# A fused layer-norm, modulation and attention kernel: another order and division of the work in the ramp

## The diff under test

Loads: unit 0 of x leads ScalarE's queue, the modulation weights follow in two pieces (scale rows, shift rows), and the constants and unit 1 lead the other queue. VectorE takes the statistics of units 0 to 7 (with its own statistics instruction), the normalisations of units 0 to 3 and the query rotations of units 0 to 2. The low part of the weights is made in two pieces, and the key/value part is rounded straight from PSUM. ScalarE's statistics begin at unit 8. TensorE gets 4, 5 and 3 zero products between its first stages (and 11 for 9 at the start). The scores of unit 0 and all that belongs to step 0 move into the hand-written ramp, and the steps start at 1. Waits are counted anew for the stages that are now divided between two engines. The steps from 1 on have the order of before.

```diff
+FIRST_STATS, FIRST_NORMS, FIRST_Q_ROPES = 8, 4, 3
+FIRST_STEP = 1
-WARM = 9
+WARM = 11
 # sync
-            load(0, 0)
+            sp.dma_start(const_in_sb[:], consts).then_inc(const_in, 16)
+            load(1, 1)
             sp.dma_start(w_kv_sb[:], w_kv).then_inc(kv_in, 16)
-            sp.dma_start(w_qkv_sb[:, :, 0:DQ], w_q_t).then_inc(w_q_in, 16)
-            for u in range(1, LOAD_AHEAD):
+            sp.dma_start(w_q_sb[:], w_q_t).then_inc(w_q_in, 16)
+            for u in range(2, LOAD_AHEAD):
 # gpsimd
+            def first_rstd(u):
+                pool.wait_ge(first_veps_done, u + 1)
+                pool.tensor_tensor(rstd_sb[:, u:u + 1], veps_sb[:, u:u + 1], const_sb[:, 1:2], ALU.pow).then_inc(rstd_done, 1)
...
-            rstd(0, 0, 1)
-            rstd(1, 1, 1)
+            first_rstd(0)
+            first_rstd(1)
+            v_one_columns()
             shift(0, 0)
+            first_rstd(2)
             h_low(0, 0)
             shift(1, 1)
-            rstd(2, 2, 2)
-            k_rope(0, 0)
+            first_rstd(3)
             h_low(1, 1)
             shift(2, 2)
-            q_rope(0, 0)
+            k_rope(0, 0)
+            rstd(4, 4, 2)
             h_low(2, 2)
-            rstd(4, 4, 2)
             k_rope(1, 1)
             shift(3, 3)
-            q_rope(1, 1)
+            k_rope(2, 2)
             h_low(3, 3)
-            k_rope(2, 2)
+            shift(4, 4)
             rstd(6, 6, 2)
+            h_low(4, 4)
+            k_rope(3, 3)
             steps(pool, step)
 # vector
+            def w_kv_low():
+                dve.wait_ge(w_hi_done, 2)
+                dve.tensor_tensor(w_lo_sb[:, :, DQ:], pt_ps[:, 0:KT * 2 * GD].rearrange("p (k n) -> p k n", k=KT),
+                                  w_hi_sb[:, :, DQ:].bitcast(F32), ALU.subtract).then_inc(w_lo_done, 1)
+            def stats(u):
+                p = u % LOADS
+                dve.wait_ge(x_in[p], (16 // LOADS) * (u - p) + 16)
+                if u >= 2:
+                    dve.wait_ge(first_stats_done, u - 1)
+                dve.bn_stats(bn_sb[:, u % 2], of_unit(u)).then_inc(bn_done, 1)
+            def stats_sum(u):
+                dve.wait_ge(bn_done, u + 1)
+                dve.bn_aggr(mv_sb[:, u], bn_sb[:, u % 2]).then_inc(first_stats_done, 1)
+            def add_eps(u):
+                dve.wait_ge(first_stats_done, u + 1)
+                dve.tensor_scalar(veps_sb[:, u:u + 1], mv_sb[:, u, 1:2], EPS, None, ALU.add).then_inc(first_veps_done, 1)
+            def first_norm(u):
+                dve.wait_ge(rstd_done, u + 1)
+                if u >= 2:
+                    dve.wait_ge(xt_done, u - 1)
+                dve.tensor_scalar(xhat_sb[:, u % 2], of_unit(u), mv_sb[:, u, 0:1], rstd_sb[:, u:u + 1],
+                                  ALU.subtract, ALU.mult).then_inc(first_norm_done, 1)
+            def first_q_rope(u):   # q_rope's tensor_tensor, on VectorE
...
-            scale()
-            mod(0, 0)
-            w_qkv_low()
-            mod(1, 1)
-            k_turn(0, 0)
-            mod(2, 2)
-            mod(3, 3)
-            q_turn(0, 0)
-            k_turn(1, 1)
-            mod(4, 4)
+            stats(0); stats_sum(0); add_eps(0)
+            stats(1); stats_sum(1); add_eps(1)
+            first_norm(0); scale(); first_norm(1); stats(2)
+            w_q_low(); mod(0, 0)
+            stats_sum(2); add_eps(2); w_kv_low(); stats(3)
+            mod(1, 1); first_norm(2)
+            stats_sum(3); add_eps(3); stats(4)
+            mod(2, 2); stats_sum(4); stats(5)
+            first_norm(3); stats_sum(5); stats(6)
+            first_q_rope(0); mod(3, 3); q_turn(0, 0); k_turn(0, 0)
+            stats_sum(6); stats(7); first_q_rope(1); stats_sum(7)
+            q_turn(1, 1); k_turn(1, 1); mod(4, 4)
+            first_q_rope(2); row_max(0, 0); k_turn(2, 2)
+            mod(5, 5); subtract_max(0, 0)
             steps(dve, step)
 # scalar
-            act.dma_start(ada_sb[:], ada_t).then_inc(ada_in, 16)
-            act.dma_start(const_in_sb[:], consts).then_inc(const_in, 16)
+            act.dma_start(of_unit(0), x_units[0]).then_inc(x_in[0], 16)
+            act.dma_start(ada_sb[:, :, 0:B + D], ada_t[:, :, 0:B + D]).then_inc(scale_rows_in, 16)
+            act.dma_start(ada_sb[:, :, B + D:], ada_t[:, :, B + D:]).then_inc(shift_rows_in, 16)
...
-            mean(0, 0); variance(0, 0); mean(1, 1); variance(1, 1); norm(0, 0)
-            w_kv_out(); w_qkv_high(); shift_out(); norm(1, 1)
-            mean(2, 2); mean(3, 3); variance(2, 2); variance(3, 3)
-            h_high(0, 0); h_high(1, 1)
-            mean(4, 4); mean(5, 5); variance(4, 4)
-            qk_out(0, 0); v_blocks(0, 0); norm(2, 2); norm(3, 3); variance(5, 5)
-            qk_out(1, 1); v_blocks(1, 1); h_high(2, 2)
-            mean(6, 6); mean(7, 7); variance(6, 6); variance(7, 7); norm(4, 4)
-            qk_out(2, 2); v_blocks(2, 2); h_high(3, 3)
-            for u in range(8, VARIANCE):
-                mean(u, u); variance(u, u)
-            norm(5, 5); mean(VARIANCE, VARIANCE)
+            w_q_high(); shift_out(); w_kv_high()
+            h_high(0, 0); mean(8, 8); h_high(1, 1); variance(8, 8)
+            qk_out(0, 0); v_blocks(0, 0); h_high(2, 2); mean(9, 9); mean(10, 10)
+            qk_out(1, 1); v_blocks(1, 1); norm(4, 4); variance(9, 9); variance(10, 10)
+            qk_out(2, 2); v_blocks(2, 2); h_high(3, 3); norm(5, 5)
+            mean(11, 11); mean(12, 12); variance(11, 11); h_high(4, 4)
+            qk_out(3, 3); norm(6, 6); v_blocks(3, 3); exps(0, 0)
             steps(act, step)
 # tensor
-            modulation(0, s_ps); kv_weights(); modulation(1, y_ps)
-            xhat_t(0, 0); xhat_t(1, 1); qkv(0, 0); qkv(1, 1)
-            xhat_t(2, 2); xhat_t(3, 3); qkv(2, 2); xhat_t(4, 4)
+            modulation(0, s_ps); modulation(1, y_ps); kv_weights()
+            xhat_t(0, 0); xhat_t(1, 1); warm(4, o_ps)
+            xhat_t(2, 2); qkv(0, 0); xhat_t(3, 3); qkv(1, 1); warm(5, o_ps)
+            qkv(2, 2); xhat_t(4, 4); warm(3, o_ps)
+            scores(0, 0); xhat_t(5, 5); qkv(3, 3); diff_t(0, 0)
             steps(pe, step)
```

More of the change, by code:

```diff
@@ L93, in cond_attention_kernel @@
         unused_sb = sb("unused_sb", [P, 2, D])
-        nmu_part_sb = sb("nmu_part_sb", [P, STAT_BUFFERS])
-        var_sb = sb("var_sb", [P, STAT_BUFFERS])
-        const_sb = sb("const_sb", [P, 3])
+        bn_sb = sb("bn_sb", [P, 2, 6])
+        mv_sb = sb("mv_sb", [P, STAT_BUFFERS, 2])
+        const_sb = sb("const_sb", [P, 4])
         veps_sb = sb("veps_sb", [P, STAT_BUFFERS])
@@ L125, in cond_attention_kernel @@
         o_ps = bank("o_ps")
-        const_in, ada_in, kv_in, w_q_in, w_o_in = (sem(n) for n in ("const_in", "ada_in", "kv_in", "w_q_in", "w_o_in"))
+        const_in, kv_in, w_q_in, w_o_in = (sem(n) for n in ("const_in", "kv_in", "w_q_in", "w_o_in"))
+        scale_rows_in, shift_rows_in = sem("scale_rows_in"), sem("shift_rows_in")
         const_ready = sem("const_ready")
@@ L141, in cond_attention_kernel @@
         x_in = [sem("x_in_%d" % n) for n in range(LOADS)]
+        bn_done = sem("bn_done")
+        first_stats_done = sem("first_stats_done")
+        first_veps_done = sem("first_veps_done")
+        first_norm_done = sem("first_norm_done")
+        first_q_rope_done = sem("first_q_rope_done")
         mean_done = sem("mean_done")
@@ L180, in steps @@
         def steps(eng, step):
-            for i in range(FIRST_FULL):
+            for i in range(FIRST_STEP, FIRST_FULL):
                 step(0, i)
@@ L192, in at, with of_unit @@
                 stage(turn * BODY + (i + ahead), (i + ahead) % BODY)
+        def of_unit(u):
+            return x_sb[:, bass.ds(u, 1), :].rearrange("p u d -> p (u d)")
         block = ctx.enter_context(nc.Block())
@@ L242, in _ @@
             pool.memset(const_sb[:, 2:3], ROOT_D).then_inc(const_ready, 1)
+            pool.memset(const_sb[:, 3:4], -1.0).then_inc(const_ready, 1)
             pool.memset(k_bd_sb[:], 0.0).then_inc(k_zeroed, 1)
             pool.memset(v_bd_sb[:], 0.0).then_inc(v_zeroed, 1)
[L245 to L249, removed]
+            pool.wait_ge(const_ready, 4)
@@ new lines, in v_one_columns @@
+            def v_one_columns():
+                pool.wait_ge(const_in, 16)
+                pool.wait_ge(v_zeroed, 1)
+                for n in range(V_BUFFERS):
+                    pool.tensor_copy(v_bd_sb[:, n, :, :, HD], mask_sb.unsqueeze(1).broadcast_to([P, G, BU])).then_inc(v_ones, 1)
+            def first_rstd(u):
+                pool.wait_ge(first_veps_done, u + 1)
+                pool.tensor_tensor(rstd_sb[:, u:u + 1], veps_sb[:, u:u + 1], const_sb[:, 1:2], ALU.pow).then_inc(rstd_done, 1)
@@ L258, in rstd @@
-                pool.wait_ge(veps_done, u + size)
+                by_vector = isinstance(u, int) and u < FIRST_STATS
+                to_nmu = const_sb[:, 3:4] if by_vector else const_sb[:, 2:3]
+                if by_vector:
+                    pool.wait_ge(first_stats_done, u + size)
```

(164 more changed lines are left out.)

25 lines of the change are left out of this document (10 added, 15 removed).

## The program it belongs to

```python
proj = cond @ W_ada.T + b_ada                      # (128, 512)
scale, shift = proj[:, :256], proj[:, 256:]
h = layernorm(x) * (1 + scale[:, None]) + shift[:, None]
q = h @ Wq.T;  c_kv = h @ Wkd.T                    # 16 heads; latent of 64
k = c_kv @ Wku.T;  v = c_kv @ Wvu.T                # 4 heads
q = q * cos + rotate_half(q) * sin;  k = k * cos + rotate_half(k) * sin
y = softmax(q @ k.T / 4) @ v                       # within a sequence
out = x + y @ Wo.T
```

## The kernel as it stood

| | before |
|---|---|
| time, median of 3 runs | 176.54 us |
| the profiled execution's own time | 177.2 us |
| its span in the trace | 175.4 us |
| mean granted TensorE clock | 0.951 |
| TensorE busy | 158.0 us (90%) |
| GpSimd (POOL) busy | 145.6 us (83%) |
| VectorE (DVE) busy | 127.8 us (73%) |
| ScalarE (ACT) busy | 121.8 us (69%) |
| chain that ended last | PE 71%, POOL 11%, issue 6%, DMA 4%, DVE 3% |

### Its profile

How to read it: one execution, slowest core, us unless ns; L and a number is a source line. 1 busy time by engine, 2 the same in 40 slices (tenths; PEclk the granted TensorE clock), 3 DMA queues, 4 the chain that set the end, 5 groups by cost and what they waited for, 6 DMA issues and landing times.

```text
span 175.4 us, 4198 instructions
## 1 busy us (share of the span) xinstructions
PE 158.0 (90%) x1062; PEld 144.4 (82%) x1062; DVE 127.8 (73%) x292; ACT 121.8 (69%) x389; POOL 145.6 (83%) x285
## 2 busy tenths in 40 slices
PE   7915768599999999999999999999999999999972
PEld 7704547497999899989998999888999899999851
DVE  0140125468998799879997998799889988899871
ACT  2596778996988798879887988797657564444110
POOL 7546599999999999999999999999999999985000
PEclk9995556999999999999999999999999999999999
DMA  5973000000232233322332232321112111111111
GB/s 188 288 230 87 9 7 17 15 15 8 75 81 73 77 79 79 75 73 77 82 77 71 71 79 65 89 48 47 45 47 48 46 45 47 47 47 47 48 58 62
DMA packets 28455, 12.13 MB, mean 69 GB/s; under 512 B 19537, under 2 KB 28177, under 8 KB 28433
## 3 DMA queue, kind: packets, MB, share of 16 engines
q1 hardware_dynamic: 28144, 11.12, 24.6%
q10 hardware_dynamic: 288, 0.76, 1.2%
HBM read 5.57 MB, written 4.19 MB: 56 GB/s over the span
## 4 chain that ended last, share of the span: by engine, by line
PE 71%; POOL 11%; issue 6%; DMA 4%; DVE 3%; ACT 1%; SPq 1%; POOLq 0%; ACTq 0%
PE qkv_ps L645 17%; PE s_ps L621 15%; PE o_ps L667 14%; PE y_ps L680 14%; PE pt_ps L656 8%; DMA x_sb<-x 4%; PE xt_ps L630 3%; POOL h_lo_sb L281 2%; POOL h_sb L269 2%; POOL rstd_sb L259 1%; POOL q_rope_sb L310 1%; POOL k_swap_sb L297 1%; POOL k_rope_sb L303 1%; POOL k_rope_sb L290 1%; DVE max_sb L380 1%
## 5 line engine op out<-in xcount | busy, mean ns | idle before, releaser
L310 POOL TENSOR_TENSOR q_rope_sb<-qk_sb,const_in_sb 128x512 f32<-128x512 f32 x32 | 41.0, 1280 | 0.0
L621 PE MATMUL s_ps<-k_bd_sb,q_t_sb 128*128 128x128 f32 x256 | 34.9, 280 | 0.7 <-issue 0.7
L680 PE MATMUL y_ps<-v_bd_sb,prob_t_sb 128*128 128x68 f32 x256 | 33.2, 273 | 2.2 <-ACT prob_t_sb L539 2.2
L667 PE MATMUL o_ps<-w_o_sb,y_t_sb 128*128 128x256 f32 x128 | 33.1, 380 | 0.8 <-DVE x_sb L416 0.8
L680 PEld LDWEIGHTS y_ps<-v_bd_sb,prob_t_sb 128*128 128x128 f32 x256 | 31.1, 192 | 3.2 <-ACT prob_t_sb L539 2.8
L621 PEld LDWEIGHTS s_ps<-k_bd_sb,q_t_sb 128*128 128x128 f32 x256 | 31.9, 196 | 1.2 <-issue 1.1
L539 ACT ACTIVATE prob_t_sb<-pt_ps 128x512 f32<-128x512 f32 x32 | 19.0, 594 | 15.7 <-PE pt_ps L656 15.3
L373 DVE STREAM_TRANSPOSE q_t_sb<-q_rope_sb 128x512 f32<-128x512 f32 x32 | 22.4, 701 | 8.6 <-POOL q_rope_sb L310 8.6
L530 ACT ACTIVATE v_bd_sb<-qkv_ps 32x64 f32<-32x64 f32 x128 | 27.3, 214 | 1.1
L281 POOL TENSOR_TENSOR h_lo_sb<-h_sb,h_hi_sb 128x256 fp32r<-128x256 f32 x32 | 23.5, 734 | 2.8 <-ACT h_hi_sb L513 2.8
L667 PEld LDWEIGHTS o_ps<-w_o_sb,y_t_sb 128*128 128x128 f32 x128 | 23.4, 189 | 2.8 <-DVE y_t_sb L411 1.1
(11 more groups left out here) (47 smaller groups left out, 260.9 us busy)
## 6 DMA issues: line engine op xcount, KB each, us to landing
x_sb<-x SPq DMA_DIRECT2D x32, 128.0 KB, 2.3
out<-x_sb SPq DMA_DIRECT2D x32, 128.0 KB, 1.7
k_bd_sb<-k_t_sb SPq DMA_DIRECT2D x128, 16.0 KB, 1.8
ada_sb<-ada_t ACTq DMA_DIRECT2D x1, 640.0 KB, 4.5
w_qkv_sb<-w_q_t SPq DMA_DIRECT2D x1, 256.0 KB, 5.1
w_o_sb<-w_o_t SPq DMA_DIRECT2D x1, 256.0 KB, 3.1
const_in_sb<-consts ACTq DMA_DIRECT2D x1, 100.0 KB, 4.6
w_kv_sb<-w_kv SPq DMA_DIRECT2D x1, 96.0 KB, 5.0
```

What stands on the lines that cost most here:

```text
L310: pool.tensor_tensor(q_rope_sb[:, p].rearrange("p r s c -> p s r c"), qk_sb[:, p, 0:DQ].rearrange("p (r c) -> p r c", c=HD).unsqueeze(1).b ...
L621: last = pe.matmul(s_ps[:, g * P:(g + 1) * P], q_t_sb[:, p, g * J:(g + 1) * J].rearrange("p j t -> p (j t)"), k_bd_sb[:, p, g].rearrange(" ...
L667: last = pe.matmul(o_ps[:, 0:D], y_t_sb[:, p, l], w_o_sb[:, l], start=(l == 0), stop=(l == GH - 1))
L680: last = pe.matmul(y_blocks[:, g // 2, g % 2], prob_t_sb[:, n % 2, g], v_bd_sb[:, n % V_BUFFERS, g], start=True, stop=True)
```

## Measured

Run time went down by 3.2%.

| | before | changed |
|---|---|---|
| time, median | 176.35 us (4 runs, 176.13 to 177.01) | 171.42 us (4 runs, 169.36 to 172.27) |
| ratio | | 0.9676, 95% interval 0.9585 to 0.9766 |
| span of the profiled execution | 175.4 us | 170.5 us |
| mean granted TensorE clock | 0.951 | 0.98 |
| ScalarE busy | 121.8 us | 111.4 us |

The ratio leaves out every run more than 1.5% above the fastest of its kernel, here that of 172.27 us, and isn't given where this leaves one run, while a median is of all runs. The changed kernel scatters by 2.9 us from run to run, where the kernel before scatters by 0.9 us, and the profiled execution is the slowest of the four (172.27 us); differences of a few tenths of a microsecond mean nothing here.

The account below looks back on a forecast made before the run. TensorE was taken to bound the kernel from about 40 to 170 us, so only an earlier start counts: 7.2 us up to the first scores plus 0.8 behind them, 176.5 - 8.0 = 168.5. It predicted 168.7 us, between 166.0 and 172.5.

Parts of the forecast that it names:

- what bounds the kernel, and the sign: From about 40 us TensorE bounds untouched steps, which only begin earlier; faster by over 0.5% had chance 0.91.
- the rounding behind ScalarE's statistics: In the ramp, unit 0 of h, ready at 11.72, is rounded only from 13.22, behind statistics of units 2 and 3: 1.5 us.
- the product of unit 1: In the ramp, unit 1's q/k/v product waits until 18.13 for ScalarE's copies, delayed by statistics and GpSimd's order: 2 us.
- with x first, the loads split: First shift, at 10.84 after the weights, comes 1.5 us earlier, with shift weights no longer behind the rounding.
- Sum: 7.2 us, first scores at 19.4.: Ramp up to the first scores: the gains add to 7.2 us, moving the first scores from 26.62 to 19.4 us.
- The same term: Up to the scores: GpSimd's 1.28 us query rotation, and TensorE waiting for unit 4's normalisation behind ScalarE's statistics: 2.2 us.
- three rotations less on GpSimd: Behind the first scores, three rotations less give GpSimd 3.8 us, of which 0.8 us counts for TensorE.
- the way to the other side: Ramp: VectorE's longer list, competing rotations and zero products cost about 9 us against 8 won, 177.8 us; slower: chance 0.05.

## Afterwards

### Why the prediction was half right

The main cause of the measured outcome is that the statistics of units 0 to 7 and the normalisations of units 0 to 3 left ScalarE. With them back there, in the old order of the lists, and the loads, zero products, rotations and weights as changed, the kernel took 178.06 us, against 176.44 us of the kernel before on the same chip; with them on VectorE and three other parts undone (load order, zero products, query rotations) it took 173.20 us. The full change took 171.42 us. The kernel of 173.20 us still had the weights rounded in parts and the new order of the lists; that of 178.06 us had to restore much of the old order on TensorE, ScalarE and GpSimd. So the two show what the whole of that division is worth, with the order that it allows; statistics, normalisations and GpSimd's small operations between them weren't tried apart. A unit's statistics take ScalarE two passes with two readings of the accumulator, about 1.08 us a unit (two units from 11.15 to 13.32 us in the trace before); VectorE's two instructions take 0.43 and 0.17 us, and VectorE was busy 0.31 of 5 us there (15 to 20 us). While ScalarE did that work, its copies out of PSUM and its roundings stood behind it, and TensorE behind them: 9.0 us of waits for ScalarE between 10 and 35 us before the change, 1.8 us after it.

**Right: what bounds the kernel, and the sign.** The forecast said that from 40 us on the steps are untouched and only their start moves. In the traces of all eight kernels that were profiled (the two, and six variants of the changed one) the rest from the scores of unit 3 to the end is 131.7 to 132.7 us, while those scores start between 36.8 and 42.7 us. The time of 171.42 us lies in the range of 166.0 to 172.5 us, in part by luck: of 7.2 us forecast up to the first scores 1.6 us came true, and 3.3 us came behind them (4.9 us of the span less 1.6), where 0.8 us was forecast.

**Right: the rounding behind ScalarE's statistics (1.5 us) and the product of unit 1 (2 us).** Unit 0 of h waited from 11.72 to 13.22 us for its rounding, and after the change from 13.61 to 13.65 us. From the product of unit 0 to that of unit 1 it was 4.4 us (13.76 to 18.13) and is 2.7 us (15.26 to 17.96): 1.7 us where 2 us were forecast.

**Wrong: "with x first, the loads split" the first shift starts 1.5 us earlier.** It started 2.2 us later in the profiled execution, 13.00 us against 10.84. The modulation weights now stand behind unit 0 of x, and TensorE, out of zero products, waited 2.3 us for them. Its granted clock was 0.80 from 5 to 10 us, and its 16 modulation records took 3.8 us (1.91 + 1.92) instead of 2.6 us (1.45 + 1.16). Another execution with the same loads, of the kernel with copied key blocks, waited 1.6 us at the same place and kept a granted clock of 1.00: from the first modulation product to the first q/k/v product it took 6.0 us there and 7.5 us here. Putting the loads back into the old order gave 171.57 us, no gain that can be told from the scatter; TensorE then waited 2.0 us for the shift rows, until 8.13 us. The early x was not put to use either: VectorE had normalised unit 0 at 5.51 us, but TensorE's list has its transpose behind the modulation and key/value products, and it started at 11.95 us. No kernel with the transpose ahead of them was run. On top, the new list puts zero products and the transpose of unit 2 ahead of the first q/k/v product, whose rounded input was ready at 14.07 us and which started at 15.26.

**Wrong, the step that failed: "Sum: 7.2 us, first scores at 19.4."** They started at 25.03 us, 1.6 us earlier than before, 5.6 us short of the forecast. Most of that is the step just told: the first shift, forecast 1.5 us earlier, ended 1.9 us later (3.4 us). From the start of the rounding to the first q/k/v product 1.1 us were lost (0.54 us before, 1.61 us after), which the sum put at nothing. The product of unit 1 gave 1.7 us of 2. From there to the scores 1.4 us were won of 2.2 (8.49 us before, 7.07 us after), and here the sum left out the path through the keys: turned at 19.67 us, then four transfers of 16 KB each, issued 0.6 to 0.7 us apart, landing 1.8 to 3.1 us after issue, the last at about 24.9 us. In the kernel before, the last of them landed at about 23.2 us, so scores at 19.4 us would have needed this path 3.8 us shorter. With the turned queries ready at 18.87 us instead of 24.13 it became the last.

The same term was read wrong in part: the normalisation of unit 4 was put down to ScalarE's statistics of units 6 and 7, but in the kernel before ScalarE stood idle for 0.8 us ahead of it, until GpSimd had its mean and factor at 25.46 us, and these stood in GpSimd's list behind the query rotation of unit 0 and the low part of unit 2. So the rotation of 1.28 us and that wait were one chain. With the rotations back on GpSimd the first scores did wait 2.6 us for the queries, but the kernel took 172.14 us, which the scatter doesn't separate from 171.42.

The Trainium skill, page "DMA: Bandwidth & Descriptors", section "Anatomy of one DMA — SWDGE (gpsimd) path", gives each transfer on GpSimd's path a nearly constant part of about 2.0 us whatever its size. The key transfers here go by another path, issued by SyncE, so they are no test of it; they took 1.8 to 3.1 us to landing, a median of 2.0 us.

**Wrong: three rotations less on GpSimd, "of which I count 0.8" behind the first scores.** The lead grew from 1.6 us at the first scores to 4.1 us at the scores of unit 3 (42.68 - 38.54). TensorE's waits behind the first scores, up to 45 us, were 2.7 us and are 0.9 us; the longest, for the first probabilities from ScalarE, went from 1.5 to 0.9 us. So the gain stands mostly where the forecast saw almost none. The three rotations aren't its cause: with them alone back on GpSimd the scores of unit 3 started at 37.95 us, no later than in the changed kernel, while with the statistics and normalisations back on ScalarE they started at 42.29 us. The first scores are a poor mark: with the key blocks copied by ScalarE they started at 21.89 us, 3.1 us earlier, and the kernel took 171.16 us.

**A slip in the way to the other side.** A cost of 9 us against a gain of 8 ends at 177.5 us (176.5 + 1), not at 177.8; the point of 168.7 us is also 0.2 us above the sum of 168.5.

What stays open: why the full change is 1.8 us faster than the kernel with load order, zero products and rotations undone together (173.20 - 171.42); the intervals of their ratios just touch (0.9585 to 0.9766 and 0.9761 to 0.9886). Undone singly, zero products, load order and rotations cost 0.9, 0.2 and 0.7 us by the medians, each inside the 2.9 us over which the changed kernel scatters. With all three undone, the chain that ended last runs through GpSimd and its query rotations from 17.7 to 29 us, so the rotations may count there; that is argued from the trace and not shown. The scatter goes with TensorE's granted clock in part: the changed kernel's span was 167.5 us at a clock of 1.00 and 169.5 to 170.5 us at 0.98 to 0.99; but with the rotations on GpSimd the execution at 1.00 had the longest span, 170.7 us.

### What to carry to other kernels

In a ramp, look for the engine whose list mixes early work of later units with the copies that the next stage waits for, and give the early work to an idle engine; with the order of the lists that this allows it was worth 3.2 us here, without the other three parts. Before summing the stalls on one path, follow the other paths into the same instruction: the keys' path with its four small transfers took 5.4 us from the turn to the scores and became the last wait as soon as the rest got shorter. An input that is loaded earlier helps only if the list of the engine that reads it has it earlier too. Measure a ramp at the first step from which all versions run alike, here the scores of unit 3, not at the first instruction of a stage.

### What the runs showed of the hardware

The same tensor_tensor of 128x512 f32 took 1.28 us on GpSimd (mean of 29) and 0.68, 0.70 and 0.95 us on VectorE. The Trainium skill, page "Trainium Architecture — The Big Picture", section "The five engines, in one table", calls GpSimd twice as slow as VectorE in streaming elementwise work; by the median of the three, 0.70 us, it was 1.8 times here. The time of landing of the same first loads moved the first modulation product between 6.3 and 7.7 us in four executions with the same order of loads (the changed kernel, and it with no zero products, with rotations on GpSimd and with copied key blocks). A granted clock of 0.50 in the ramp, 10 to 15 us in the run without zero products, cost nothing that the scatter lets be seen: 172.32 us against 171.42, with ratios to the kernel before of 0.9682 and 0.9676.
